# A mixture-of-experts layer: 63 tiles of 256 slots and 9 of 128 in place of 71 of 256, and the last norm moved into the experts' block

**Profile.** The page is one execution under the profiler, slowest core; times in us unless marked ns, Lnnn a source line. Parts: engine busy times, 40 slices in busy tenths (PEclk is TensorE's granted clock), DMA queues, the critical chain, the costliest instruction groups (busy, mean ns, idle before and its releaser), DMA issues. The chain is left out here.

```text
span 1357.2 us, 27232 instructions
## 1 busy us (share of the span) xinstructions
PE 1149.5 (85%) x8690; PEld 953.7 (70%) x8690; DVE 760.5 (56%) x1826; ACT 483.1 (36%) x909; POOL 690.2 (51%) x783
## 2 busy tenths in 40 slices
PE   6689778888777770499999999999999999999950
PEld 3456556566565550388888888888888888888840
DVE  2458778769867664244554455445544455445516
ACT  2235454444543520233333333333333333333312
POOL 3024277557837766344554455545554555455424
PEclk9889898788877765699999999999999999999985
DMA  4112222322313210245544444445544444444427
GB/s 129 54 55 93 75 81 77 102 67 63 110 56 98 70 31 12 63 69 81 77 77 80 78 77 79 81 73 81 78 82 77 78 78 80 77 80 77 75 25 247
DMA packets 172144, 106.64 MB, mean 79 GB/s; under 512 B 109820, under 2 KB 165168, under 8 KB 171760
## 3 DMA queue, kind: packets, MB, share of 16 engines
q1 hardware_dynamic: 140656, 66.59, 19.7%
q0 software_dynamic: 31360, 38.30, 17.6%
HBM read 51.35 MB, written 34.87 MB: 64 GB/s over the span
## 5 line engine op out<-in xcount | busy, mean ns | idle before, releaser
L1246 PE MATMUL psu<-xT,w_up 128*128 128x256 f16 x3408 | 386.3, 274 | 36.4 <-DMA xT<-xg 36.4
L1214 POOL DMA_INDIRECT token_sums<-y,rec x142 | 235.8, 1661 | 335.9 <-ACT y L1291 311.3
L1246 PEld LDWEIGHTS psu<-xT,w_up 128*128 x3408 | 334.8, 98 | 76.4 <-issue 36.5
L1261 PE MATMUL psy<-w_down,hh 128*128 x2272 | 375.8, 273 | 0.0
L1261 PE MATMUL psy<-w_down,hl 128*128 x1136 | 309.6, 273 | 0.0
L1283 ACT ACTIVATE h<-psu,up_scale 128x512 f32<-128x512 f32 x284 | 195.1, 687 | 173.9 <-PE psu L1246 159.9
L1261 PEld LDWEIGHTS psy<-w_down,hh 128*128 128x128 f16 x2272 | 222.3, 98 | 25.7
L1317 DVE SCALAR_TENSOR_TENSOR hl<-h,h_scale,hh 128x512 f16<-128x512 f32 x284 | 213.4, 751 | 10.1
L1305 DVE TENSOR_SCALAR gate<-rec,y_scale 128x2 f32<-128x2 f32 x71 | 16.2, 229 | 310.3 <-ACT y L1291 294.3
L1315 DVE TENSOR_SCALAR hh<-h,h_scale 128x512 f16<-128x512 f32 x284 | 139.1, 490 | 76.8 <-ACT h L1283 71.8
L1291 ACT ACTIVATE y<-psy,gate 128x256 f32<-128x256 f32 x142 | 59.5, 469 | 329.1 <-PE psy L1261 329.1
(11 more groups left out here) (204 smaller groups left out, 1273.3 us busy)
## 6 DMA issues: line engine op xcount, KB each, us to landing
w_down<-in_L_ffn_up_w_dram SPq DMA_DIRECT2D x8, 1024.0 KB, 5.4
w_down<-in_L_ffn_down_w_dram SPq DMA_DIRECT2D x7, 1024.0 KB, 6.1
XA<-in_x_dram SPq DMA_DIRECT2D x32, 128.0 KB, 2.4
XRES<-in_x_dram SPq DMA_DIRECT2D x32, 128.0 KB
token_sums<-X SPq DMA_DIRECT2D x32, 128.0 KB, 3.8
token_rows<-XR SPq DMA_DIRECT2D x32, 128.0 KB
sums<-token_sums SPq DMA_DIRECT2D x8, 512.0 KB, 7.5
out_dram<-sums SPq DMA_DIRECT2D x8, 512.0 KB, 2.9
```

Of the source, the lines that this page charges most:

```text
L1214: pool.indirect_dma_start(acc, bass.IndirectOffsetOnAxis(ap=rec[:, t % RING, j, 0:1], axis=0), y[:, t % 2, j, :], None, compute_op=ALU.add ...
L1246: ins = pe.matmul(psu[use % UBANKS][:, i * SLOTS:(i + 1) * SLOTS], w[:, ws, c, m:m + P], xT[:, t % 2, xs * CC + c, :], start=(n == 0), sto ...
L1261: ins = pe.matmul(ytile(t)[:, j, :], (hh, hl)[hs][:, t % 2, c, j * P:(j + 1) * P], w[:, ws, c, :], start=(n == 0), stop=(n == 3 * HC - 1))
```

**Starting point.**

| what | value |
|---|---|
| time, median of 3 (lowest to highest) | 1358.94 us (1358.13 to 1359.33) |
| profiled execution, its own time / its span | 1359.07 us / 1357.2 us |
| TensorE matmul busy, whole span | 1149.5 us (85%) |
| VectorE / ScalarE / GpSimd busy, whole span | 760.5 / 483.1 / 690.2 us |
| last table operation of VectorE ends | 536.8 us |
| last scatter of records by GpSimd ends | 546.9 us |
| first matmul of the experts' block | 561.05 us |
| last result of a tile made by ScalarE ends | 1309.05 us |
| last normalisation by ScalarE ends | 1353.82 us |

**Reference program.**

```python
B, N, C, E, K, H = 4, 1024, 256, 8, 4, 1024
routing_weights = softmax(x @ router_w)
w, idx = top_k(routing_weights, K)          # 4 of 8 experts for each token
w = w / w.sum(-1)
h = gelu(einsum("bsd,edh->bseh", x, up_w))
y = einsum("bseh,ehd->bsed", h, down_w)
out = sum(w[..., None] * take(y, idx), axis=2)
x = layernorm(x + out)
```

**Change tried.** The number of blocks of 128 slots that suffices for any counts is 135. They are laid out as 63 tiles of 256 slots, which come first, and 9 tiles of 128 slots: 63 x 256 + 9 x 128 = 17,280 slots, where 71 x 256 = 18,176 were before. An up product of a small tile has 128 columns instead of 256, and four of them fill one bank where two did; its down products keep 256 columns but are half as many. The tables on VectorE are built for the two kinds of tile, with thirteen more operations. TensorE loads a tile's expert into a register once, not once for the up and once for the down products. The last norm's instructions stand at the end of the experts' block on each engine, and the queue that loads the sums waits for the last two tiles' scatters itself. A partition now holds 32 tokens that follow each other in DRAM, where it held every 128th token. VectorE normalises one tile of each group of four and ScalarE three, where each did two.

```diff
-ETILES = (TOPK * B * N + EXP * (SLOTS - 1)) // SLOTS
+BLOCKS = (TOPK * B * N + EXP * (P - 1)) // P
+FULL = (BLOCKS - EXP) // SB
+ETILES = FULL + BLOCKS - SB * FULL
...
-PER = N * B // SLOTS
+PER = N * B // P
...
-        experts(nc, k, rows, acc, slots)
-        last_norm(nc, k, acc, out)
+        experts(nc, k, rows, acc, slots, out)
...
-                done(dve.tensor_reduce(tiles[:, :], cmpt[:, :, :], AX_X, ALU.add))
+                done(dve.tensor_reduce(blocks[:, :], cmpt[:, :, :], AX_X, ALU.add))
+                done(dve.tensor_reduce(tiles[:, :], cmpt[:, :, 1:PER:2], AX_X, ALU.add))
                 done(dve.tensor_tensor_scan(endt[:, :], ones[:, 0:EXP], tiles[:, :], 0.0, ALU.mult, ALU.add))
-                done(dve.tensor_tensor(past[:, :, 1:EXP + 1], iof[:, 0:ETILES].unsqueeze(2).to_broadcast([P, ETILES, EXP]),
-                                       endt[:, :].unsqueeze(1).to_broadcast([P, ETILES, EXP]), ALU.is_ge))
+                done(dve.tensor_tensor(start[:, :], endt[:, :], tiles[:, :], ALU.subtract))
+                done(dve.tensor_scalar(endt[:, :], endt[:, :], float(FULL), None, ALU.min))
+                done(dve.tensor_scalar(start[:, :], start[:, :], float(FULL), None, ALU.min))
+                done(dve.tensor_tensor(tiles[:, :], endt[:, :], start[:, :], ALU.subtract))
+                done(dve.scalar_tensor_tensor(out=blocks[:, :], in0=tiles[:, :], scalar=-float(SB), in1=blocks[:, :], op0=ALU.mult, op1=ALU.add))
+                done(dve.tensor_tensor_scan(endb[:, :], ones[:, 0:EXP], blocks[:, :], 0.0, ALU.mult, ALU.add))
+                done(dve.tensor_tensor(startb[:, :], endb[:, :], blocks[:, :], ALU.subtract))
...
+                done(dve.tensor_tensor(past[:, 0:FULL, 1:EXP + 1], iof[:, 0:FULL].unsqueeze(2).to_broadcast([P, FULL, EXP]),
+                                       endt[:, :].unsqueeze(1).to_broadcast([P, FULL, EXP]), ALU.is_ge))
+                done(dve.tensor_tensor(past[:, FULL:ETILES, 1:EXP + 1], iof[:, 0:ETILES - FULL].unsqueeze(2).to_broadcast([P, ETILES - FULL, EXP]),
+                                       endb[:, :].unsqueeze(1).to_broadcast([P, ETILES - FULL, EXP]), ALU.is_ge))
...
+                for at, base, size in ((slice(0, FULL), first, SLOTS), (slice(FULL, ETILES), expert_slot, P)):
+                    n_at = at.stop - at.start
+                    done(dve.tensor_tensor(parts[:, at, :], hot[:, at, :], base[:, :].unsqueeze(1).to_broadcast([P, n_at, EXP]), ALU.mult))
+                    done(dve.tensor_reduce(slot_sum[:, at], parts[:, at, :], AX_X, ALU.add))
+                    done(dve.scalar_tensor_tensor(out=k["tile_slot"][:, at], in0=iof[:, 0:n_at], scalar=float(size), in1=slot_sum[:, at], op0=ALU.mult, op1=ALU.add))
...
+        def parts(t):
+
+            return SB if t < FULL else 1
+
+        def size(t):
+
+            return P * parts(t)
+
+        def parts_to(t):
+
+            return sum(parts(u) for u in range(t + 1))
+
+        def moved(t):
+
+            return 16 * sum(parts(u) for u in range(t % 2, t + 1, 2))
+
+        def chunks(t):
+
+            return 512 // size(t)
+
+        def groups_to(t):
+
+            return sum(HC // chunks(u) for u in range(t + 1))
+
+        def groups(t):
+
+            return range(groups_to(t) - HC // chunks(t), groups_to(t))
...
-                for j in range(SB):
+                    sp.wait_ge(up_ready, groups_to(t - 2))
+                for j in range(parts(t)):
...
+            for t in (ETILES - 2, ETILES - 1):
+                sp.wait_ge(y_added[t % 2], moved(t))
+            for g in range(GROUPS):
+                sp.dma_start(s[:, g * G:(g + 1) * G, :], sums_in[:, g * G:(g + 1) * G, :]).then_inc(sums_loaded[g], 16)
+            for g in range(GROUPS):
+                sp.wait_ge(normed_v, (g + 1) * BY_DVE)
+                sp.wait_ge(normed_s, (g + 1) * (G - BY_DVE))
+                sp.dma_start(normed_out[:, g * G:(g + 1) * G, :], s[:, g * G:(g + 1) * G, :]).then_inc(stored, 16)
+            sp.wait_ge(stored, 16 * GROUPS)
...
-            def up_products(t):
-                e = expert_of(t)
-                pe.wait_ge(xt_loaded[t % 2], added(t))
+            def up_products(t, e):
+                pe.wait_ge(xt_loaded[t % 2], moved(t))
                 w = k["wu"][:, bass.ds(e, 1), :, :, :].rearrange("p e s c h -> p (e s) c h")
-                for g in range(NG):
-                    use = NG * t + g
+                for g, use in enumerate(groups(t)):
                     if use >= UBANKS:
                         pe.wait_ge(gelu_ready, use - UBANKS + 1)
-                    for i in range(GRP):
-                        m = (GRP * g + i) * P
+                    for i in range(chunks(t)):
+                        m = (chunks(t) * g + i) * P
                         n = 0
                         for c in range(CC):
                             for ws, xs in ((0, 0), (0, 1), (1, 0)):
-                                ins = pe.matmul(psu[use % UBANKS][:, i * SLOTS:(i + 1) * SLOTS], w[:, ws, c, m:m + P], xT[:, t % 2, xs * CC + c, :],
+                                ins = pe.matmul(psu[use % UBANKS][:, i * size(t):(i + 1) * size(t)], w[:, ws, c, m:m + P], xT[:, t % 2, xs * CC + c, 0:size(t)],
...
-            def down_products(t):
-                e = expert_of(t)
-                pe.wait_ge(hl_ready, NG * (t + 1))
+            def down_products(t, e):
+                pe.wait_ge(hl_ready, groups_to(t))
                 w = k["wd"][:, bass.ds(e, 1), :, :, :].rearrange("p e s c d -> p (e s) c d")
-                for j in range(SB):
+                for j in range(parts(t)):
...
+            before = expert_of(0)
+            up_products(0, before)
             for t in range(1, ETILES):
-                up_products(t)
-                down_products(t - 1)
-            down_products(ETILES - 1)
+                now = expert_of(t)
+                up_products(t, now)
+                down_products(t - 1, before)
+                before = now
+            down_products(ETILES - 1, before)
...
+            for g in range(GROUPS):
+                act.wait_ge(fshift_ready, g + 1)
+                for i in range(g * G + BY_DVE, (g + 1) * G):
+                    act.activation(s[:, i, :], s[:, i, :], ACT.Identity, scale=frstd[:, i:i + 1], bias=fshift[:, i:i + 1]).then_inc(normed_s, 1)
...
             def norm_group(g):
-                dve.wait_ge(rstd_ready, g + 1)
-                for i in range(g * G, g * G + G // 2):
-                    dve.tensor_scalar(s[:, i, :], s[:, i, :], mv[:, i, 0:1], rstd[:, i:i + 1], ALU.subtract, ALU.mult).then_inc(normed_v, 1)
+                dve.wait_ge(frstd_ready, g + 1)
+                for i in range(g * G, g * G + BY_DVE):
+                    dve.tensor_scalar(s[:, i, :], s[:, i, :], fmv[:, i, 0:1], frstd[:, i:i + 1], ALU.subtract, ALU.mult).then_inc(normed_v, 1)
...
```

More of the change, by code:

```diff
@@ L303, in attention @@
         steps, cmpt, tiles, endt, start, first = carve(PER), carve(EXP, PER), carve(EXP), carve(EXP), carve(EXP), carve(EXP)
+        blocks, endb, startb = carve(EXP), carve(EXP), carve(EXP)
         expert_slot, iof, io, expi = carve(EXP), carve(ETILES), carve(ETILES).bitcast(I32), carve(EXP).bitcast(I32)
@@ L862, in tile_tables @@
-                done(dve.tensor_reduce(slot_sum[:, :], parts[:, :, :], AX_X, ALU.add))
-                done(dve.scalar_tensor_tensor(out=k["tile_slot"][:, :], in0=iof[:, :], scalar=float(SLOTS), in1=slot_sum[:, :], op0=ALU.mult, op1=ALU.add))
+                done(dve.scalar_tensor_tensor(out=expert_slot[:, :], in0=tiles[:, :], scalar=float(SLOTS), in1=expert_slot[:, :], op0=ALU.mult, op1=ALU.add))
+                done(dve.scalar_tensor_tensor(out=expert_slot[:, :], in0=startb[:, :], scalar=-float(P), in1=expert_slot[:, :], op0=ALU.mult, op1=ALU.add))
@@ L1133, in _, with experts @@
             pe.matmul(small_into(("cnt",))[:, 0:EXP], ones[:, :], counted[:, :, 0], start=True, stop=True).then_inc(sm_ready, 1)
-def experts(nc, k, rows, acc, slots):
+def experts(nc, k, rows, acc, slots, out):
     st = ExitStack()
@@ L1167, in experts @@
         gate_ready, table_loaded = sem("gate_ready"), sem("warm_ready")
+        G = 4
+        GROUPS = NT // G
+        BY_DVE = 1
+        s = sb("sums", [P, NT, C])
+        fstat = sb("fstat", [P, 2, 6])
+        fmv = sb("fmv", [P, NT, 2])
+        fvar = sb("fvar", [P, NT])
+        frstd = sb("frstd", [P, NT])
+        fprod = sb("fprod", [P, NT])
+        fshift = sb("fshift", [P, NT])
+        sums_loaded = [sem(f"sums_loaded{g}") for g in range(GROUPS)]
+        fstats_ready, fmv_ready, fvar_ready, frstd_ready, fprod_ready, fshift_ready = (
+            sem("fstats_ready"), sem("fmv_ready"), sem("fvar_ready"), sem("frstd_ready"), sem("fprod_ready"), sem("fshift_ready"))
+        normed_v, normed_s, stored = sem("normed_by_vector"), sem("normed_by_scalar"), sem("stored")
+        sums_in = acc[0:B * N, :].rearrange("(p t) c -> p t c", p=P)
```

(76 more changed lines are left out.)

25 lines of the change are left out of this document (1 added, 24 removed).

**Outcome.** Run time went down by 2.2%.

The changed kernel took 1328.72 us (median of 4 runs, 1326.95 to 1329.52), the kernel before 1358.54 us in the same comparison: a ratio of 0.9778, 95% interval 0.9761 to 0.9795. The profiled execution took 1329.19 us, with a span of 1327.2 us. So 29.8 us went.

The account below looks back on a forecast made before the run. The prediction took the matrix engine (TensorE) to set the time from 561 to about 1308 us. From 1358.9 us it subtracted 32 us for the experts' matmuls and 9.5 us for the tail: 1317 us, between 1309 and 1328 us.

Parts of the forecast that it names:

- the register loads: Between tiles on TensorE: they show no gap there, so halving them was put at nothing.
- the added table operations: On the vector engine, ahead of the last scatter of records (536.8 against 546.9 us): said to cost nothing.
- fewer unused slots on the engine that sets the time: Experts' matmuls on TensorE: 744 us for 71 full tiles becomes 660 us for 63 plus 52 us for nine small: 32 us less.
- the size of a small tile: Experts' matmuls on TensorE: up matmuls of 128 columns at an estimated 0.065 us, so 5.7 us a tile, 52 us for nine.
- 0.109 us a matmul: Small tiles' up matmuls: the nearest bound above the estimate, the pace of the 256 column form, leaving a 13 us gain.
- The tail: After the experts' matmuls: boundary, one scatter less, norm work moved to ScalarE and larger packets together worth 9.5 us.
- the single scatter of the last tile: At the end: one scatter less, of 1.56 us and its 0.30 us, takes 1.9 us more off.
- From the first statistics to the last normalisation: Last norm's eight groups: one of two normalisations moves to ScalarE, 2.9 us less, 0.5 us more in the last group.
- The load and the store: In the tail: larger packets may give 0.5 us.
- the boundary between the blocks: Between the last scatter and the load of the sums: without it about 4.7 us go.
- The way to the other side: Small tiles held to 10.48 us by gather, transposition and scatter: nine take 94 us, kernel 1360 us; doubted, slower given 0.02.

**Why the prediction was wrong.**

It forecast 1317 us, at least 1309 and at most 1328 us, and faster; the kernel took 1328.72 us. The direction was right, and the forecast gain of 42 us was 12 us too large. It failed in the time of a tile of 128 slots; it also put two things at nothing that cost a little, the register loads and the added table operations.

**The main cause of the gain: fewer unused slots on the engine that sets the time.** In the experts' stage the matmuls follow each other in 0.109 us without a gap, and the tiling drops seven blocks of 128 slots out of 142. With the tiling alone the kernel took 1341.10 us against 1358.86 us, and the stage from the first to the last matmul of the experts shrank from 747.05 to 731.49 us. This step was right: in both kernels 1,835 matmuls fill 200 us among full tiles. Between the traces of the kernel before and of the whole change, 23.4 us went in this stage and 9.6 us behind it, and 2.9 us were added ahead of it.

**The step that failed: the size of a small tile.** The prediction gave it 5.7 us, with an estimate of 0.065 us for each of its 48 up matmuls of 128 columns. Seven of the nine took 7.0 us, with up matmuls 0.088 us apart. The estimate came from the array alone: from half of the 256 column matmul's 0.109 us and half of the time of an f32 weight load. The form itself is even faster: with the expert's weight address fixed at compile time it takes 0.056 us, a small tile 5.30 us, and the kernel 1315.73 us.
```profile
L1246 PE MATMUL psu<-xT,w_up x452: 272/273/273, 1103.6 to 1200.0; 128*128 128x256 f16 x151
L1246 PEldq FUSED_REGOPS  x313: 46/46/46, 1102.4 to 1199.9; - x157
```

The time of the f32 weight load was also misread. The row that it came from shows two such loads that overlap within 0.29 us, recorded with 183 and 229 ns, at a granted clock of 0.50 (1.2 GHz); half of 0.29 us is not the time of one at full clock. And the range was narrower than the prediction's own reasoning: it named 0.109 us a matmul, which saves only 13 us in the stage and gives 1336 us, but ended the range at 1328 us.

The Trainium skill ("TensorE: Matmul & The Clock Gate", section "Wait — 56ns, not 53.3ns?") gives 55 to 56 ns from one 128 column matmul to the next at the full clock. The trace agrees once the address is fixed: 2.62 us for 47 steps, 0.056 us. The section "Back-to-back issue gap" of that page of the Trainium skill puts a stream of weight load and matmul pairs at about 81 ns. Here such pairs, each with its own weight load, ran at 0.056 us with the address fixed, and the measurement decides.

**"The register loads between tiles show no gap, so halving them is worth nothing."** True for full tiles: 71 tiles of 256 slots with the register loaded once took 746.95 us for the stage against 747.05 us. False for the change as a whole. In a small tile the first operation for a weight address starts 0.75 us after its register load, and where the sequencer has no lead over the array such time counts. With two loads a tile the small tiles were 7.9 us apart instead of 7.0 us and the stage took 731.42 us instead of 723.68 us, 0.86 us a small tile (the whole kernel 1332.48 us instead of 1328.72 us). Of these 0.86 us some 0.65 us are the second load, by the sequencer's records. The rest is that the down products' register operations then take another form: 16 of them took 2.14 us in place of 1.92 us. A gap that doesn't show is slack of the stretch it was read in; the change made a stretch without that slack.

**The tail.** Forecast 9.5 us, measured 9.6 us between the traces; that the sum fits so well is in part luck. The wait from the end of the last scatter's issue to the first load of the sums fell from 8.1 to 2.4 us, 5.7 us, where 4.7 us were forecast. The last scatter's issue ended 1.5 us earlier after the last matmul, where 1.9 us were forecast for the single scatter of the last tile. From the first statistics to the last normalisation 1.8 us went, where 2.4 us were forecast. The load and the store gave 0.6 us, where 0.5 us were forecast. That the boundary between the blocks is what the first load had waited for is shown by two runs: with the norm put back into its own block the wait was 7.0 us, the tail 47.4 us in place of 39.6 us and the kernel 1334.92 us; with 71 tiles of 256 slots and no boundary it was 2.3 us. The boundary cost 4.6 us behind a small last tile and 5.8 us behind a full one.

**The added table operations did not cost nothing.** They end at 542.25 us, and the scatters of records run until 549.87 us, so they are not waited for. But three of these scatters on GpSimd took 1.27 to 1.32 us each and not 0.96 us while the table operations ran beside them on VectorE:

```profile
537.82 1.32 POOL L543 DMA_INDIRECT slot_records<-recs,posi  x1 [0.30 <-issue]
```

The last 16 scatters of records lasted 20.5 us in the two traces with the tables of the kernel before and 21.3 us in all six with the new tables, and from the last one's end to the first matmul of the experts it was 14.0 to 14.3 us in all eight. So the tables cost 0.8 us. That the slower scatters come from VectorE's work beside them is not shown by a run.

**What was left out: the spread of the part ahead.** The changed kernel's trace reached the first matmul of the experts 2.9 us later than that of the kernel before. Six traces of kernels whose code is the same up to there reached it between 558.92 and 565.64 us. The two earliest had a mean granted clock of 0.910 and 0.911 over the execution, the latest 0.901. So of the 2.9 us only the 0.8 us of the tables can be laid on the change. Adding up the misses by the traces: 8.6 us in the experts' stage and 2.9 us of the start make 11.5 us of the 12.

**The way to the other side** had small tiles held to 10.48 us by gather, transposition and scatter. They were not: in the changed kernel TensorE records no wait for transposed rows among the small tiles, which were 7.0 us apart. With fixed addresses the transposed rows do end the wait of three small tiles, by 0.2 to 0.6 us each, so that chain is close behind.

**What to carry to other kernels.**

Before halving the columns of a matmul, compare its new array time with what the sequencer must do for it, not only with the weight load: look in the view of its line for register operations, and divide their spacing by the matmuls they serve. An access whose address comes from a register is free only while the array work per address is longer than the operation (here 0.124 us). Judge an instruction that "shows no gap" by the slack of the new stretch, not of the old one. A boundary between blocks in front of a load costs about what the trace shows between the last landing and the issue: some 5.2 us in the kernel before, where its removal gave 4.6 us in one comparison and 5.8 us in another. Check each term of a sum, as misses of opposite sign can hide each other.

**What the runs showed of the hardware that was not expected.**

- A register operation of the up products on TensorE's sequencer is recorded with 46 ns, but they come 124 ns apart, and where the sequencer has no lead the weight load that uses one starts 96 ns after it. The recorded length tells less than half of its price. The down products' kind in the changed kernel is recorded with 32 ns and comes 112 ns apart.
- A register load is recorded with some 300 ns, and the first operation for a weight address starts 0.75 us after it.
- The sequencer's lead over the array is finite and carries over: it let two small tiles run at 3.2 us for their up products after a long stretch of full ones, and was used up from the third on, at 4.2 to 4.4 us. The register load started 1.94 us before the first matmul in the first two and 0.85 to 0.95 us in the others.
- The mean recorded weight load of 98 ns is no bound on the spacing: such loads followed each other in 56 ns.
- Table operations on VectorE that nobody waited for went along with three slower scatters on GpSimd, 1.27 to 1.32 us in place of 0.96 us, and with a stage that began 0.8 us later.
